# Expert routing weights spread by DMA and multiplied in by GpSimd, in a two-layer fp32 kernel

## What was changed

The split into bf16 parts, the spreading matmul and VectorE's second multiplication go. The weights are turned in fp32, stored to DRAM (64 KB a step) and read back by 16 DMAs a step, each row repeated over 64 partitions (256 KB each). GpSimd multiplies the Silu output by them, before VectorE multiplies with up. The two PSUM banks of p_route become the third banks of gate and up. kth_best, choose and weights move one tile earlier and the turn of the weights from n = 12 to n = 9. GpSimd's rstd pieces are put between its tiles, at n = 0 and n = 11.

```diff
-    wp = sb("route_parts", [P, TJ, PARTS, EX], BF16)
-    wT = sb("route_parts_T", [NTE, 2, T], BF16)
+    wT = sb("route_w_T", [EX, 2, T])
+    w_rep = sb("route_rep", [P, 2, ET, T])
...
-    RS, RHID = 2, 3
-    sg = sb("gated", [P, RS, T])
-    hid = sb("hidden", [P, RHID, T])
+    R = 3
+    HALF = ET // 2
+    sg = sb("gated", [P, R, T])
+    hid = sb("hidden", [P, R, T])
...
-    p_g = [pb(f"p_gate{k}", [P, T]) for k in range(2)]
-    p_u = [pb(f"p_up{k}", [P, T]) for k in range(2)]
-    p_w = [pb(f"p_route{k}", [P, T]) for k in range(2)]
+    p_g = [pb(f"p_gate{k}", [P, T]) for k in range(R)]
+    p_u = [pb(f"p_up{k}", [P, T]) for k in range(R)]
...
+    def before(signal, s, n):
+
+        return signal.at(s, n + 1 - R) if n >= R else signal.at(s - 1, min(MT, MT - R + 1 + (n + 1) % R))
...
+        def save_weights(s, b):
+            sp.wait_ge(w_copied.sem, w_copied.at(s))
+            for k in range(2):
+                sp.wait_ge(w_here[k].sem, w_here[k].at(s - 2))
+            sp.dma_start(route_scratch[b], wT[:, b, :]).then_inc(w_saved.sem, 16)
+
+        def spread_weights(s, b, n):
+
+            if n == 0:
+                sp.wait_ge(w_saved.sem, w_saved.at(s))
+                sp.wait_ge(weighted.sem, weighted.at(s - 2))
+            rows = route_scratch[b, PAIR * n:PAIR * (n + 1), :].unsqueeze(1).broadcast_to([PAIR, EH, T])
+            sp.dma_start(w_rep[:, b, n, :], rows).then_inc(w_here[n // HALF].sem, 16)
+
+        def store(s):
             sp.wait_ge(added.sem, added.at(s))
             sp.dma_start(out[s].rearrange("(j p) d -> p j d", p=P),
                          xr[:, TJ * (s + FRONT):TJ * (s + FRONT + 1), :]).then_inc(stored, 16)
+
+        for s in range(NB):
+            save_weights(s, s % 2)
+            for n in range(ET):
+                spread_weights(s, s % 2, n)
+            if s >= 2:
+                store(s - 2)
...
-                last = nc.tensor.matmul(p_m[0:NTE, j * P:(j + 1) * P],
-                                        wp[:, j, :, :].rearrange("p k e -> p (k e)"), ident_b[:, :],
-                                        start=True, stop=True)
+                last = nc.tensor.transpose(p_m[0:EX, j * P:(j + 1) * P], wt[:, j, :], ident)
...
         def gate_up(s, b, n):
-            k = (n + b) % 2
-            pe.wait_ge(gated.sem, gated.at(s, n - 1))
-            nc.tensor.matmul(p_g[k][:, :], W("gate", MT, P)[:, n, :], xT[:, b, :], start=True, stop=True)\
+            pe.wait_ge(gated.sem, before(gated, s, n))
+            nc.tensor.matmul(p_g[n % R][:, :], W("gate", MT, P)[:, n, :], xT[:, b, :], start=True, stop=True)\
                 .then_inc(gate_ready.sem, 1)
-            pe.wait_ge(upped.sem, upped.at(s, n - 1))
-            nc.tensor.matmul(p_u[k][:, :], W("up", MT, P)[:, n, :], xT[:, b, :], start=True, stop=True)\
+            pe.wait_ge(upped.sem, before(upped, s, n))
+            nc.tensor.matmul(p_u[n % R][:, :], W("up", MT, P)[:, n, :], xT[:, b, :], start=True, stop=True)\
                 .then_inc(up_ready.sem, 1)
-
-        def spread_w(s, b, n):
-
-            if n == 0:
-                pe.wait_ge(w_copied.sem, w_copied.at(s))
-            pe.wait_ge(weighted.sem, weighted.at(s, n - 1))
-            nc.tensor.matmul(p_w[n % 2][:, :], pick[:, n, :], wT[:, b, :], start=True, stop=True)\
-                .then_inc(w_ready.sem, 1)
 
         def down(s, n):
             if n == 0:
                 pe.wait_ge(d_read.sem, d_read.at(s - 1))
-            if n < ET:
-                pe.wait_ge(weighted.sem, weighted.at(s, n + 1))
-            else:
-                pe.wait_ge(upped.sem, upped.at(s))
-            nc.tensor.matmul(p_d[:, :], W("down", MT, D)[:, n, :], hid[:, n % RHID, :],
+            pe.wait_ge(upped.sem, upped.at(s, n + 1))
+            nc.tensor.matmul(p_d[:, :], W("down", MT, D)[:, n, :], hid[:, n % R, :],
...
-            if n == 12:
+            if n == 9:
                 w_turn(s)
...
-        def split(s):
-
-            for k in range(PARTS):
-                dve.wait_ge(split_done.sem, split_done.at(s, 2 * k))
-                if k == 0:
-                    dve.wait_ge(routed.sem, routed.at(s, 22))
-                    dve.wait_ge(w_turned.sem, w_turned.at(s - 1))
-                if k == PARTS - 1:
-                    nc.vector.tensor_copy(wp[:, :, k, :], wt[:, :, :]).then_inc(routed.sem, 1)
-                    continue
-                nc.vector.tensor_copy(wp[:, :, k, :], wt[:, :, :]).then_inc(split_done.sem, 1)
-                dve.wait_ge(split_done.sem, split_done.at(s, 2 * k + 1))
-                nc.vector.tensor_tensor(wt[:, :, :], wt[:, :, :], wp[:, :, k, :], ALU.subtract)\
-                    .then_inc(split_done.sem, 1)
-
-        def multiply_up(s, b, n):
-            k = (n + b) % 2
+        def multiply_up(s, n):
             dve.wait_ge(up_ready.sem, up_ready.at(s, n + 1))
-            dve.wait_ge(gated.sem, gated.at(s, n + 1))
-
-            dve.wait_ge(down_done.sem, down_done.at(s, n - 2) if n >= RHID else
-                        down_done.at(s - 1, MT - 1 if n == 0 else MT))
-            nc.vector.tensor_tensor(hid[:, n % RHID, :], p_u[k][:, :], sg[:, k, :], ALU.mult)\
+            if n < ET:
+                dve.wait_ge(weighted.sem, weighted.at(s, n + 1))
+            else:
+                dve.wait_ge(gated.sem, gated.at(s))
+
+            dve.wait_ge(down_done.sem, before(down_done, s, n))
+            nc.vector.tensor_tensor(hid[:, n % R, :], p_u[n % R][:, :], sg[:, n % R, :], ALU.mult)\
                 .then_inc(upped.sem, 1)
-
-        def weigh(s, n):
-            dve.wait_ge(upped.sem, upped.at(s, n + 1))
-            dve.wait_ge(w_ready.sem, w_ready.at(s, n + 1))
-            nc.vector.tensor_tensor(hid[:, n % RHID, :], hid[:, n % RHID, :], p_w[n % 2][:, :], ALU.mult)\
-                .then_inc(weighted.sem, 1)
...
                 group_ranks(s)
+            if n == 6:
+                kth_best(s)
             if n == 7:
-                kth_best(s)
+                choose(s)
             if n == 8:
-                choose(s)
-            if n == 9:
                 weights(s)
-            if n == 10:
-                split(s)
 
...
+        def weigh(s, b, n):
+            pool.wait_ge(gated.sem, gated.at(s, n + 1))
+            if n % HALF == 0:
+                pool.wait_ge(w_here[n // HALF].sem, w_here[n // HALF].at(s))
+            nc.gpsimd.tensor_tensor(sg[:, n % R, :], sg[:, n % R, :], w_rep[:, b, n, :], ALU.mult)\
+                .then_inc(weighted.sem, 1)
+
         rstd(0, 0, x_stats, x_rstd)
-        with pool.Fori(0, NB) as s:
-            rstd(s + 1, 0, x_stats, x_rstd)
-            rstd(s - 1, 1, fo_stats, fo_rstd)
+        with pool.Fori(0, NB // 2) as m:
+            for b in range(2):
+                s = 2 * m + b
+                for n in range(MT):
+                    if n < ET:
+                        weigh(s, b, n)
+                    if n == 0:
+                        rstd(s + 1, 0, x_stats, x_rstd)
+                    if n == 11:
+                        rstd(s - 1, 1, fo_stats, fo_rstd)
```

More of the change, by code:

```diff
@@ L1912, with layer1_experts @@
 W2_PARTS = [("ident", P), ("gate", MT * P), ("up", MT * P), ("down", MT * D), ("router", EX), ("bias", EX),
-            ("lower", NG * NG), ("not_first", TJ * EX), ("pick", ET * P)]
+            ("lower", NG * NG), ("not_first", TJ * EX)]
 W2_COLS, W2_WIDTH = columns(W2_PARTS)
-def layer1_experts(nc, ctx, sems, passed, w, loaded, xr, out, NB):
+def layer1_experts(nc, ctx, sems, passed, w, loaded, route_scratch, xr, out, NB):
     def sb(name, shape, dtype=F32):
@@ L1948, in layer1_experts @@
     ident = W("ident")
-    NTE = PARTS * EX
-    pick = sb("pick_b", [NTE, ET, P], BF16)
-    ident_b = sb("ident_b", [P, P], BF16)
     st = sb("e_stats", [P, 2, TJ, 6])
@@ L1991, in layer1_experts @@
     set_pe = sem("l2_set_pe")
-    SET_VEC = 5
+    SET_VEC = 3
     def hold(eng):
@@ L2003, in layer1_experts @@
     scored = signal("scalar", "scored")
-    ROUTE = 23
+    ROUTE = 22
     routed = signal("vector", "routed", ROUTE)
-    split_done = signal("vector", "split_done", 2 * (PARTS - 1))
     w_turned = signal("tensor", "w_turned")
@@ L2010, in layer1_experts @@
     up_ready = signal("tensor", "up_ready", MT)
-    w_ready = signal("tensor", "w_ready", ET)
+    w_saved = signal("sync", "w_saved", 16)
+    w_here = [signal("sync", f"w_here{k}", 16 * HALF) for k in range(2)]
     gated = signal("scalar", "gated", MT)
     upped = signal("vector", "upped", MT)
-    weighted = signal("vector", "weighted", ET)
+    weighted = signal("gpsimd", "weighted", ET)
     down_done = signal("tensor", "down_done", MT, 2)
@@ L2030, in layer1_experts @@
     block = ctx.enter_context(nc.Block())
+    def before(signal, s, n):
+        return signal.at(s, n + 1 - R) if n >= R else signal.at(s - 1, min(MT, MT - R + 1 + (n + 1) % R))
     @block.sync
     def _(sp):
-        for s in range(NB):
+        prime(sp, "sync")
+        def save_weights(s, b):
```

(78 more changed lines are left out.)

## The computation

```python
scores = sigmoid(x @ router_weight.T)                 # 32 experts
sfc = scores + router_bias
# best 2 of 4 groups of 8 experts, then the best 4 experts of those
topk_w = take(scores, topk_idx)
topk_w = topk_w / (topk_w.sum(-1, keepdims=True) + 1e-20) * 2.5
hidden = silu(x @ gate_w.T) * (x @ up_w.T)            # 64 wide in each expert
mixed = sum over the chosen experts of topk_w * (hidden @ down_w.T)
out = mixed + shared_expert(x)                        # one ungated expert, 128 wide
```

## Baseline

| | value |
|---|---|
| median of the runs | 4355.18 us |
| the profiled execution, its own time | 4354.97 us |
| its span | 4353.2 us |
| mean granted TensorE clock | 0.898 |
| PE busy, whole span | 3686.2 us (85%) |
| DVE busy | 3496.3 us (80%) |
| ACT busy | 2353.1 us (54%) |
| POOL busy | 2101.7 us (48%) |
| q1 DMA | 199.47 MB, 13.3% of 16 engines |

### Profiler output for the unedited kernel

The page is one execution under the profiler, slowest core; times in us unless marked ns, Lnnn a source line. Parts: engine busy times, 40 slices in busy tenths (PEclk is TensorE's granted clock), DMA queues, the critical chain, the costliest instruction groups (busy, mean ns, idle before and its releaser), DMA issues. The chain is left out here.

```text
span 4353.2 us, 52924 instructions
## 1 busy us (share of the span) xinstructions
PE 3686.2 (85%) x12710; PEld 1304.4 (30%) x12710; DVE 3496.3 (80%) x5399; ACT 2353.1 (54%) x3591; POOL 2101.7 (48%) x1358
## 2 busy tenths in 40 slices
PE   3888878888788887888886699999999969999999
PEld 0222222222222222222222133333333324444444
DVE  2998999989999899998981588788888857667766
ACT  2665566755666556665662166666666623333333
POOL 2877788777887788877881122122222210000000
PEclk7898888988889888998898599899989879999999
DMA  3111111111111111111110211111111100000000
GB/s 116 56 48 64 64 56 43 49 62 65 55 42 51 61 65 54 42 53 59 65 54 32 81 58 42 49 59 44 46 59 54 41 23 6 5 5 5 5 8 8
DMA packets 104363, 201.81 MB, mean 46 GB/s; under 512 B 7406, under 2 KB 30846, under 8 KB 103710
## 3 DMA queue, kind: packets, MB, share of 16 engines
q1 hardware_dynamic: 104094, 199.47, 13.3%
HBM read 161.22 MB, written 37.29 MB: 46 GB/s over the span
## 5 line engine op out<-in xcount | busy, mean ns | idle before, releaser
L1009 POOL TENSOR_TENSOR state<-state,c_rep 128x1024 f32<-128x1024 f32 x512 | 1203.4, 2359 | 414.6 <-DVE state L854 388.2
L854 DVE TENSOR_TENSOR_SCAN state<-decay,p_drive 128x1024 f32<-128x1024 f32 x512 | 1170.7, 2287 | 57.2 <-DVE p_drive L846 17.2
L1692 DVE TENSOR_REDUCE row_max<-p_scores 128x1 f32<-128x512 f32 x1088 | 685.5, 679 | 160.2 <-PE p_scores L1438 158.4
L1586 ACT ACTIVATE probs_T<-p_scores_T 128x512 f32<-128x512 f32 x1024 | 563.6, 597 | 342.6 <-PE p_scores_T L1456 337.9
L687 ACT ACTIVATE decay<-dt_rep,a_neg 128x511 f32<-128x511 f32 x1030 | 672.6, 711 | 111.1 <-DVE state L854 102.9
L846 DVE TENSOR_TENSOR p_drive<-dtu_rep,p_b 128x1024 f32<-128x1024 f32 x512 | 627.0, 1225 | 91.4 <-DMA dtu_rep<-dt_scratch 29.3
L450 PE MATMUL p_y<-state,w 128*32 128x512 f32 x2064 | 618.3, 682 | 0.0
L439 PE MATMUL p_b<-b_parts,pick_b 128*128 128x512 bf16 x514 | 218.5, 426 | 341.0 <-DVE p_drive L846 339.8
L1438 PE MATMUL p_scores<-k_stack,q_stack 72*128 72x512 bf16 x1088 | 454.4, 430 | 31.2 <-DMA q_stack<-q_k_scratch 20.3
L1456 PE MATMUL p_scores_T<-q_stack,k_stack 75*128 75x512 bf16 x1024 | 413.1, 413 | 56.3 <-DMA q_stack<-minus_max_parts 44.7
L706 ACT ACTIVATE ffn_raw<-p_ffn,w 128x512 f32<-128x512 f32 x208 | 142.4, 685 | 500.5 <-PE p_ffn L510 250.5
(11 more groups left out here) (231 smaller groups left out, 4794.2 us busy)
## 6 DMA issues: line engine op xcount, KB each, us to landing
c_rep<-c_scratch SPq DMA_DIRECT2D x136, 256.0 KB
dt_rep<-dt_scratch SPq DMA_DIRECT2D x132, 256.0 KB
dtu_rep<-dt_scratch SPq DMA_DIRECT2D x132, 256.0 KB
k_stack<-q_k_scratch SPq DMA_DIRECT2D x216, 96.0 KB
q_stack<-q_k_scratch SPq DMA_DIRECT2D x216, 96.0 KB
dt_scratch<-dt_dtu SPq DMA_DIRECT2D x34, 512.0 KB, 5.4
q_k_scratch<-q_k_parts SPq DMA_DIRECT2D x36, 384.0 KB, 2.8
w<-w_in SPq DMA_DIRECT2D x1, 4456.0 KB, 14.4
```

What stands on the lines that cost most here:

```text
L854: nc.vector.tensor_tensor_scan(flat(pair(hs, j)), flat(pair(dA, j)), flat(p_dr[:, :, :]), 0.0, ALU.mult, ALU.add).then_inc(scanned.sem, 1)
L1009: nc.gpsimd.tensor_tensor(pair(hs, j), pair(hs, j), crep[:, j % NG0, :].unsqueeze(1).broadcast_to([P, 2, T]), ALU.mult)\
L1586: nc.scalar.activation(pt[:, i % RP, :], p_st[i % 2][:, :], ACT.Exp).then_inc(exped.sem, 1)
L1692: nc.vector.tensor_reduce(mx[:, j, h:h + 1], p_s[i % 3][:, :], AX.X, ALU.max).then_inc(maxed.sem, 1)
```

## A guess before measuring

TensorE was taken to bound the experts' stage. 57 us leaving its queue, less 4 (fp32 turn), 34 (two new waits) and 5 (first DRAM trip), gave 14 us won: 4341 us, stated as 4340, range 4305 to 4370 us.

## Measured

Slower: a run takes 16.7% more time than it did.

| | before | after |
|---|---|---|
| median of the runs | 4355.6 us | 5081.76 us (5061.35 to 5099.47) |
| ratio, 95% interval | | 1.1667 [1.1619, 1.1715] |
| the profiled execution's span | 4353.2 us | 5084.1 us |
| mean granted TensorE clock | 0.898 | 0.844 |
| q1 DMA | 199.47 MB | 266.58 MB |

The kernel is 726 us slower, 17%. The lines of the page of the kernel after: the span, busy times, the slices, the chain that ended last, and two of the costliest groups (busy, mean ns | idle before, releaser).

A forecast was written before the change was run, and what follows sets the result against it.

The forecast's parts named there:

- 16 spreading matmuls of 0.22 us a step leave TensorE's queue, 57 us in all: Experts' stage: TensorE's queue loses the spreading matmul, 0.22 us each, 16 in each of 16 steps, so 57 us leave.
- the fp32 turn gives 4 us back: Experts' stage, TensorE: turning the weights in fp32 costs 0.2 us a step, 4 us in all.
- The transfers, 4 MB a step, have some 17 us and should arrive in time later: Spread weights read back from DRAM: after the first step, 4 MB a step arrive within some 17 us, adding no wait.
- the trip through DRAM ahead of the first step: Before the first experts' step the weights' store and read-back is in the open, costing about 5 us.
- The way to the other side: Slower case: spread weights' first half late, or step-start waits lower the clock; 3 us a step, 4388 us; slower 0.17.
- GpSimd's multiplication of 512 columns takes 1.2 us: Between Silu and VectorE's multiplication: estimated 1.2 us for 512 columns, from 2.36 us measured for 1024.
- Waits some 1.4 us a step: TensorE at the weights' turn, n = 9: arrives after 13.4 us, weights done 14.7 us after gate 5.
- the input's turn: TensorE at n = 3: normalising the input, behind tiles 0 to 2 and GpSimd's rstd, comes about 0.7 us late.

## Afterwards

### Why the prediction was wrong

The forecast was 4340 us, from a sum of 57 us won and 43 us lost. The kernel took 5082 us.

- **16 spreading matmuls of 0.22 us a step leave TensorE's queue, 57 us in all, and the fp32 turn gives 4 us back: right for the queue, but not what the kernel gets.** TensorE bounded the stage before, busy for 200 of 200 us. With the transfers on sixteen engines, the turn at n = 11 and the multiplication on VectorE, the step without the loop's jump lasted 46.2 us against 49.4 us before, 3.2 us less where 3.3 were forecast. The step with the jump lasted 50.5 us, which the forecast had not seen. So this kernel took 4332.7 us against 4347.7 us before, 15 us less and not 53. That this is near the 14 us of the forecast's sum is chance, as its waits are others.
- **"The transfers, 4 MB a step, have some 17 us and should arrive in time later": the step that failed, and the main cause.** It had no rate behind it. Each transfer has the expert as its outermost dimension, and that has 2 rows. It ran on 2 of the 16 DMA engines (share 0.13), at 50 GB/s: 16 transfers took 87 us, and the first eight alone 44.6 us, where 17 us were to do. This is the main cause of the 726 us. With the same 16 transfers of 256 KB cut so that 64 partitions are outermost, 226 GB/s moved and the kernel took 4445.3 us: some 636 of the 726 us were gone by this alone. The Trainium skill, "DMA: Bandwidth & Descriptors", section "Why a DMA increments its semaphore by 16 and not by 1", says that a transfer from such a queue is split over the largest number of engines, up to 16, that divides the slowest dimension of both sides. The trace agrees: a share of 0.13, 2 engines, here, and a share of 0.26, 4 engines, for the first stage's transfers with an outermost dimension of 4. The forecast also put the trip through DRAM ahead of the first step at 5 us: TensorE stood idle for 40 us there, and for 7.5 us with sixteen engines.
- **The cost was sized as lateness, but it is a loop.** The transfers of a step need its routing, the routing sits behind tile 8 of the step before, and tile 8 needs the second half of the step before's transfers. So a step is transfers and tiles one after the other: 87 + 7 = 94 us, against 49.4 us before. With the weights of only 8 of the 16 tiles transferred a step was still 78.9 us, though 44 us of transfers would have fitted beside the tiles.
- **The way to the other side was named (the weights land late), its size was not:** 3 us a step were put against it, and it was 44.6 us.
- **GpSimd's multiplication of 512 columns takes 1.2 us: right** (1.27 us).
- **"Waits some 1.4 us a step" at the turn of the weights: too small.** With the transfers on sixteen engines it was 4.0 us, and without any transfers too; the input's turn waited 1.2 us where 0.7 us were said. The multiplication of tile 5 came 5.1 us after its gate, as forecast, and the queue reached the turn after 13.8 us (13.4 forecast), but the weights were done after 17.8 us and not after 14.7. VectorE's operations that take two tensors from SBUF waited for GpSimd's multiplication to end: biased 0.73 us in place of 0.28, group_score 0.87 for 0.19, allowed 1.00 for 0.28, equal_kth 1.35 for 0.28, 2.9 us a step more, where its multiplications from PSUM kept their 0.69 us. These 2.9 us are nearly all of the 3.1 us by which the weights were later than forecast. (Its own figures, 14.7 less 13.4 us, give a wait of 1.3 us and not 1.4.) With the turn put two tiles later (4424.4 us) TensorE waited as much, half of it at tile 8 behind another such operation and half at the loop's jump; with the multiplication then put back on VectorE the kernel took 4332.7 us, 92 us less, and the four operations took their old times. How much of the 92 us is this hold-up, and how much GpSimd's 1.27 us in the chain of a tile, was not told apart. The Trainium skill, "SBUF — State Buffer", section "SBUF: two separate sides", calls it an exclusive lock on a shared pair of ports: a VectorE operation with two SBUF inputs and a GpSimd operation that reads SBUF don't run together. The rows agree, as equal_kth ended 0.14 us after GpSimd did.
- **Waits were priced without the clock.** Behind the wait of 4.0 us the granted clock was 0.50 from 3967.2 to 3971.2 us, and two matmul slots took 1.71 us each in place of 0.86. That is part of the 94 us that stayed with transfers on sixteen engines.

### What to carry to other kernels

Before a transfer is called hidden, give it a rate: read the outermost dimension of both sides, and look in the trace for a transfer of the same kind with its DMA share. Then ask whether what it waits for itself waits for its last delivery: in such a loop its time adds to the work instead of hiding behind it. Before work is moved to GpSimd, look at what VectorE runs beside it: here its operations with two operands in SBUF took up to 1.07 us longer, and those with one in PSUM did not. And compare the steps of a loop one by one: a gain of 3.2 us in each of them was mostly eaten by every second one.

### What the runs showed of the hardware

- Engines that are busy are not bytes: 8 DMA engines writing 8 neighbouring partitions moved 57 GB/s at a share of 0.53, and 4 engines over 128 partitions 101 GB/s at 0.26.
- Ahead of its first multiplication behind the loop's jump VectorE sat idle for 3.1 us in the kernel before, 4.5 us in the changed one without transfers, and 7.8 us with sixteen engines at work and the multiplication on VectorE. In the last case the step was 4.3 us longer than its neighbour; before, all steps were alike. The reason was not tested.
- With transfers on 2 engines the queue backs up into the issuer: an issue took 5.15 us (median) in the changed kernel and 0.61 us with sixteen engines.
- The store of 256 KB to the output, issued behind the transfers, took 14.9 us to land in the changed kernel, and 2.3 us before.
- One wait of 4.0 us on TensorE was enough for the clock to go from 1.00 to 0.50 in it, and between 3973 and 3985 us, with TensorE busy throughout since 3967.13 us, it was back at 1.00.
